# Gathering source rows once per tile of edges, into a ring read by register address

### What does this kernel compute?

```python
h = relu(layernorm(x))
q, k, v = h @ Wq + bq, h @ Wk + bk, h @ Wv + bv     # (12500, 4 heads, 32)
e = edge_attr @ We                                    # (200000, 4, 32)
kj, vj = k[src] + e, v[src] + e
alpha = einsum('ehc,ehc->eh', q[dst], kj) / sqrt(32)
ex = exp(alpha - segment_max(alpha, dst)[dst])
alpha = ex / (segment_sum(ex, dst)[dst] + 1e-16)
out = segment_sum(vj * alpha, dst) + h @ Wskip + bskip
g = gelu(gelu(out @ W1 + b1) @ W2 + b2)
return x + out + g
```

### Which lines change?

GpSimd gathers once per tile (1564 with one of padding) instead of once per item, into a ring of 16 tiles. The first stage also makes a record for each group: the blocks of its four items, the gather count that VectorE must wait for, the place of each item's tile in the ring, and its tile's number within the group's attribute load. VectorE reads these into registers, and its adds of the edge term to k and to v are split into four each, as an item's rows lie at an address from a register. TensorE's edge product is split likewise. The sum k + e goes into a buffer of its own. SyncE loads the attributes of a group with one DMA instead of four. All loops of the edge stage are unrolled.

```diff
+KNOWN = 5
+VR = LAG + 1
+HR = LAG + 3
+TR = 16
...
+        tkv = sb("tkv", [P, TR, 2 * D])
+        kq = sb("kq", [P, GI, D])
...
+        def numbers(engine, waiter, n, lo, hi, least, most):
+            j, g = n // GB, n % GB
+            waiter.wait_ge(rec_in[j % BR], 16 * (j // BR + 1))
             return nc.values_load_multi_w_load_instructions(
+                rec[0:1, j % BR, g, lo:hi], engines=[engine], min_val=least, max_val=most,
...
         def _(pool):
-            def step(turn, s):
-                n = UNR * turn + s
-                jj = s // GB
-                batch = ((erec_in[jj], 16 * (turn + 1)),) if s % GB == 0 else ()
-                wait_apart(pool, setup, (alpha_done, n - SLOTS + 1), *batch)
-                for i in range(GI):
-                    t = GI * (s % GB) + i
-                    nc.gpsimd.indirect_dma_start(
-                        out=kvr[:, s % SLOTS, i, :], out_offset=None, in_=kv_dram,
-                        in_offset=bass.IndirectOffsetOnAxis(ap=erec[:, jj, t:t + 1], axis=0)).then_inc(kv_in[s % SLOTS], 16)
+            def landed(t):
+                pool.wait_ge(tile_in[t % TR], 16 * (t // TR + 1))
+            for t in range(NTG):
+                j, u = t // BI, t % BI
+                if u == 0:
+                    pool.wait_ge(src_in[j % SR], 32 * (j // SR + 1))
+                groups = None
+                if t % 2 == 0 and t + 1 >= TR:
+                    gone = t + 1 - TR
+                    groups = nc.gpsimd.value_load(free[0:1, gone // BI % SR, gone % BI:gone % BI + 1], min_val=1, max_val=NG)
+                if t >= KNOWN:
+                    landed(t - KNOWN)
+                if groups is not None:
+                    pool.wait_ge(v_done, groups)
+                nc.gpsimd.indirect_dma_start(
+                    out=tkv[:, t % TR, :], out_offset=None, in_=kv_dram,
+                    in_offset=bass.IndirectOffsetOnAxis(ap=sidx[:, j % SR, u:u + 1], axis=0), engine_sem=issued).then_inc(tile_in[t % TR], 16)
+            for t in range(NTG - KNOWN, NTG):
+                landed(t)
+            for k in range(KNOWN + GI):
+                nc.gpsimd.memset(idle[:, k:k + 1], 0.0).then_inc(issued, 1)
...
-                    dve.wait_ge(kv_in[slot], 16 * GI * (UNR // SLOTS * turn + s // SLOTS + 1))
+                    places = numbers(EngineType.DVE, dve, n, 2 * GI, 3 * GI, 0, TR - 1)
+                    need = V.value_load(rec[0:1, j % BR, n % GB, GI:GI + 1], min_val=KNOWN + 1, max_val=NTG + KNOWN + GI)
                     dve.wait_ge(e_ps, n + 1)
-                    pe_ = p_e[:].rearrange("e (i c) -> e i c", i=GI)
-                    V.tensor_tensor(kpart, kpart, pe_, ALU.add).then_inc(k_done, 1)
+                    wait(dve, alpha_done, n)
+                    dve.wait_ge(issued, need)
+                    for i in range(GI):
+                        last = V.tensor_tensor(kq[:, i, :], tkv[:, bass.ds(places[i], 1), 0:D].rearrange("e a c -> e (a c)"),
+                                               p_e[:, i * D:(i + 1) * D], ALU.add)
+                    last.then_inc(k_done, 1)
...
-                    V.tensor_tensor(val[:, s % RING, :, :, 0:C], kvr[:, slot, :, D:2 * D].rearrange("e i (h c) -> e i h c", h=H),
-                                    p_e[:].rearrange("e (i h c) -> e i h c", i=GI, h=H), ALU.add).then_inc(v_done, 1)
+                    for i in range(GI):
+                        last = V.tensor_tensor(val[:, n % VR, i, :, 0:C],
+                                               tkv[:, bass.ds(places[i], 1), D:2 * D].rearrange("e a (h c) -> e (a h) c", h=H),
+                                               p_e[:, i * D:(i + 1) * D].rearrange("e (h c) -> e h c", h=H), ALU.add)
+                    last.then_inc(v_done, 1)
...
+                tiles = numbers(EngineType.PE, pe, n, GI + 1, 2 * GI, 0, GI - 1)
                 pe.wait_ge(at_sb, n + 1)
                 wait(pe, v_done, n)
-                T.matmul(p_e[:], at[:], we4[:].rearrange("a i c -> a (i c)"), start=True, stop=True).then_inc(e_ps, 1)
+                T.matmul(p_e[:, 0:D], at[:], we4[:, 0, :], start=True, stop=True)
+                for i in range(1, GI):
+                    last = T.matmul(p_e[:, i * D:(i + 1) * D], at[:], we4[:, bass.ds(tiles[i - 1], 1), :].rearrange("a i c -> a (i c)"),
+                                    start=True, stop=True)
+                last.then_inc(e_ps, 1)
```

More of the change, by code:

```diff
@@ L39 @@
 NG = NI // GI
-SLOTS = 4
-RING = 2 * GB
 LAG = GB + GB // 2
+NTG = NT + 1
+NTB = -(-NTG // BI)
+KNOWN = 5
+VR = LAG + 1
+HR = LAG + 3
+TR = 16
+AR = 3
+ATTR_AHEAD = 2
+SR = 7
+BR = 5
+RW = 12
 PAD = 1 << 14
@@ L137, in index_and_nodes @@
         cpx = sb("cpx", [NC, 2, 4, H, CW])
-        bti = sb("bti", [NC, P], I32)
+        tmin = sb("tmin", [P, NC], I32)
+        slot = sb("slot", [P, NC], I32)
+        slotf = sb("slotf", [P, NC])
+        lastb = sb("lastb", [P, NC], I32)
+        lasti = sb("lasti", [P, NC], I32)
+        lastg = sb("lastg", [P, NC], I32)
+        freef = sb("freef", [P, NC])
+        rect = sb("rect", [NC, P // GI, RW], I32)
+        tile0 = sb("tile0", [NC, P // GI])
+        freet = sb("freet", [NC, P], I32)
         cap = sb("cap", [1, 1])
-        erec = sb("erec", [P, NC, 4, 2 * BI], I32)
+        srct = sb("srct", [P, NC, P], I32)
+        ndlt = sb("ndlt", [P, NC, P])
         PARTS = ((0, 2), (2, 4), (4, CB))
@@ L174, in index_and_nodes @@
             MID = 4
-            TR = -(-NC // 4)
+            TQ = -(-NC // 4)
             @block.sync
@@ L422, in _ @@
                 dve.wait_ge(small_ps, 1)
-                V.tensor_copy(bti[:], p_i[0:NC, 0:P]).then_inc(small_sb, 1)
+                of = [p_r[0:NC, f, :].rearrange("c (g i) -> c g i", i=GI) for f in range(4)]
+                V.tensor_copy(tile0[:], of[1][:, :, 0]).then_inc(rec_ready, 1)
+                V.tensor_copy(rect[:, :, 0:GI], of[0]).then_inc(rec_ready, 1)
+                V.tensor_scalar(rect[:, :, GI:GI + 1], of[1][:, :, GI - 1:GI], float(KNOWN + 1), None, ALU.add).then_inc(rec_ready, 1)
+                dve.wait_ge(rec_ready, 1)
+                V.tensor_tensor(rect[:, :, GI + 1:2 * GI], of[1][:, :, 1:GI],
+                                tile0[:].unsqueeze(2).broadcast_to([NC, P // GI, GI - 1]), ALU.subtract).then_inc(rec_ready, 1)
+                V.tensor_copy(rect[:, :, 2 * GI:3 * GI], of[2]).then_inc(rec_ready, 1)
+                V.tensor_copy(freet[:], p_r[0:NC, 3, :]).then_inc(rec_ready, 1)
                 dve.wait_ge(caps, 2)
@@ L524, in _ @@
                 for which, table in ((0, si), (1, ndl[:])):
-                    for m in range(TR):
-                        bank = which * TR + m
+                    for m in range(TQ):
+                        bank = which * TQ + m
                         wait(pe, tr_sb, bank - 1)
@@ L530, in _ @@
                         last.then_inc(tr_ps, 1)
-                T.transpose(p_i[0:NC, 0:P], bf[:], ident[:]).then_inc(small_ps, 1)
+                pe.wait_ge(fields, 2)
+                for f, field in enumerate((bf, tf, slotf, freef)):
+                    last = T.transpose(p_r[0:NC, f, :], field[:], ident[:])
+                last.then_inc(small_ps, 1)
                 pe.wait_ge(cp_ready, 2)
                 for d in range(2):
-                    pe.wait_ge(small_sb, 1 + d)
+                    wait(pe, small_sb, d)
                     T.transpose(p_i[0:NC, P * (1 + d):P * (2 + d)], cp[:, d, :], ident[:]).then_inc(small_ps, 1)
@@ L578, in edges @@
         one = sb("one", [1, 1])
+        idle = sb("idle", [1, KNOWN + GI])
         cpr = sb("cpr", [1, 2, 2, H * CW])
@@ L593, in edges @@
         p_ex = p_al[:, 256:256 + P]
[L595 to L597 removed]
+        tile_in = [sem(f"tile_in{i}") for i in range(TR)]
+        attr_in = [sem(f"attr_in{i}") for i in range(AR)]
+        ndl_in = [sem(f"ndl_in{i}") for i in range(2)]
         pen_in = [sem(f"pen_in{i}") for i in range(2)]
[L599 removed]
+        src_in = [sem(f"src_in{i}") for i in range(SR)]
+        rec_in = [sem(f"rec_in{i}") for i in range(BR)]
+        issued, we_in, tail_out, setup, cleared = (sem(n) for n in ("issued", "we_in", "tail_out", "setup", "cleared"))
         at_ps, at_sb, st_ps, st_sb, sq_done, onehot_done = (sem(n) for n in ("at_ps", "at_sb", "st_ps", "st_sb", "sq_done", "onehot_done"))
@@ L609, in edges, with blocks_of, behind, draining @@
         block = ctx.enter_context(nc.Block())
-        def blocks_of(engine, n):
+        def numbers(engine, waiter, n, lo, hi, least, most):
+            j, g = n // GB, n % GB
+            waiter.wait_ge(rec_in[j % BR], 16 * (j // BR + 1))
             return nc.values_load_multi_w_load_instructions(
[L614 to L630, removed]
+                rec[0:1, j % BR, g, lo:hi], engines=[engine], min_val=least, max_val=most,
+                skip_runtime_bounds_check_because="made by the first stage within these bounds")[1]
+        def blocks_of(engine, waiter, n):
```

(206 more changed lines are left out.)

247 lines of the change are left out of this document (112 added, 135 removed).

### What does the profiler show before the change?

How to read it: one execution, slowest core, us unless ns; L and a number is a source line. 1 busy time by engine, 2 the same in 40 slices (tenths; PEclk the granted TensorE clock), 3 DMA queues, 4 the chain that set the end, 5 groups by cost and what they waited for, 6 DMA issues and landing times. The chain is left out here.

```text
span 2405.1 us, 59954 instructions
## 1 busy us (share of the span) xinstructions
PE 1883.3 (78%) x11541; PEld 1311.3 (55%) x11542; DVE 1896.5 (79%) x4847; ACT 1641.6 (68%) x5236; POOL 1708.3 (71%) x1755
## 2 busy tenths in 40 slices
PE   6777777877787778777777888787878777877869
PEld 2334555655565555555555555565556555555544
DVE  7767877887787878778877887788878787877866
ACT  4455776776677677767666776677667667776736
POOL 5327777777777777777777777777777777777714
PEclk9898999999999999999999999999999999999979
DMA  8866444444444444444444444444444444444428
GB/s 238 236 176 183 123 117 121 118 120 119 121 118 120 118 121 117 119 118 119 119 119 122 119 121 118 121 119 119 117 122 118 118 119 121 119 117 119 111 79 244
DMA packets 425639, 312.84 MB, mean 130 GB/s; under 512 B 280975, under 2 KB 370556, under 8 KB 425078
## 3 DMA queue, kind: packets, MB, share of 16 engines
q0 software_dynamic: 81984, 225.10, 32.8%
q1 hardware_dynamic: 343350, 85.12, 16.0%
HBM read 279.20 MB, written 34.48 MB: 130 GB/s over the span
## 5 line engine op out<-in xcount | busy, mean ns | idle before, releaser
L713 POOL DMA_INDIRECT kvr<-kv_rows,erec x1664 | 1614.4, 970 | 507.8 <-issue 494.7
L1009 PE MATMUL p_e<-we,at 128*128 128x512 f32 x832 | 483.3, 664 | 416.5 <-DVE val L844 413.2
L839 DVE TENSOR_TENSOR kvr<-kvr,p_e 128x512 f32<-128x512 f32 x416 | 283.9, 683 | 381.2 <-DMA kvr<-kv_rows,erec 248.1
L1020 PEld LDWEIGHTS p_qd<-qt,st 128*128 128x128 f32 x3328 | 428.7, 200 | 244.0 <-issue 243.3
L904 ACT ACTIVATE onehot<-iota_f,erec 128x128 f32<-128x128 f32 x1664 | 526.4, 389 | 8.6 <-DMA erec<-item_edges 8.6
L1020 PE MATMUL p_qd<-qt,st 128*128 x3328 | 489.1, 292 | 0.0
L1043 PE MATMUL p_ag<-wv,onehot 128*128 128x132 f32 x3280 | 462.7, 283 | 26.1 <-DVE acc L741 16.3
L741 DVE TENSOR_TENSOR acc<-acc,p_ag 128x132 f32 x1640 | 457.6, 279 | 32.2 <-PE p_ag L1043 22.3
L1043 PEld LDWEIGHTS p_ag<-wv,onehot 128*128 128x128 f32 x3280 | 416.3, 195 | 38.5 <-DVE acc L741 26.4
L933 ACT ACTIVATE wv<-val,ex 128x33 f32<-128x33 f32 x1664 | 394.7, 313 | 8.9 <-issue 8.9
L1009 PEld LDWEIGHTS p_e<-we,at 128*128 128x128 f32 x832 | 128.5, 194 | 497.0 <-issue 403.1
(11 more groups left out here) (147 smaller groups left out, 1297.4 us busy)
## 6 DMA issues: line engine op xcount, KB each, us to landing
kvr<-kv_rows,erec POOLq DMA_INDIRECT x1664
araw<-in_edge_attr_dram SPq DMA_DIRECT2D x1536, 16.0 KB
kv_rows<-nodes SPq DMA_DIRECT2D x13, 896.0 KB, 4.4
skip<-skip_rows SPq DMA_DIRECT2D x24, 256.0 KB, 3.4
x<-in_x_dram SPq DMA_DIRECT2D x24, 256.0 KB, 3.7
out_dram<-res SPq DMA_DIRECT2D x24, 256.0 KB, 2.7
skip_rows<-nodes SPq DMA_DIRECT2D x13, 448.0 KB, 5.7
xs<-in_x_dram SPq DMA_DIRECT2D x29, 128.0 KB, 3.4
```

The source lines that it names most:

```text
L713: nc.gpsimd.indirect_dma_start(out=kvr[:, s % SLOTS, i, :], out_offset=None, in_=kv_dram, in_offset=bass.IndirectOffsetOnAxis(ap=erec[:, j ...
L839: V.tensor_tensor(kpart, kpart, pe_, ALU.add).then_inc(k_done, 1)
L1009: T.matmul(p_e[:], at[:], we4[:].rearrange("a i c -> a (i c)"), start=True, stop=True).then_inc(e_ps, 1)
L1020: last = T.matmul(p_qd[:, i * P:(i + 1) * P], st[:, i, :], qt[:, bass.ds(blocks[i], 1), :].rearrange("p a d -> p (a d)"), start=True, stop ...
```

### How fast was the old version?

| | |
|---|---|
| median of three runs | 2400.79 us (2398.26 to 2402.34) |
| span of the profiled execution | 2405.1 us |
| TensorE busy | 1883.3 us (78%) |
| VectorE busy | 1896.5 us (79%) |
| ScalarE busy | 1641.6 us (68%) |
| GpSimd busy | 1708.3 us (71%) |
| mean memory traffic | 130 GB/s |

### Faster or slower?

Slower: a run takes 1.7% more time than it did.

The changed kernel took 2442.19 us (median, 2435.77 to 2443.18) beside 2400.56 us for the kernel before: ratio 1.0169, 95% interval 1.015 to 1.0187. It is slower by 1.7%, although GpSimd makes 100 gathers less.

A forecast was written before the change was run, and what follows sets the result against it. The prediction took GpSimd's gathers to bound the edge stage, with VectorE close behind after the change. It summed 2401 - 127 + 30 + 8 = 2312, plus a few for nearly equal engines: 2320 us, 8 times in 10 between 2275 and 2420.

The forecast's parts named there:

- GpSimd paced the kernel before: Edge stage: GpSimd's 1664 gathers set the pace, 2122 us in all, 5.10 us a group of four items.
- Gathering once per tile saves 127 us where GpSimd paces: GpSimd, edge stage: 1564 gathers instead of 1664 at 1.275 us each, 4.79 us a group, 127 us less.
- 30 us taken off for GpSimd's own register loads: GpSimd: a register load ahead of every second gather may cost up to 0.1 us; gain reduced by 30 us.
- 8 us for a later start: Start of edge stage: VectorE may first read when ten gathers are issued instead of four, about 8 us.
- Split adds cost 0.4 us a group: VectorE: two 512-column adds become four of 128 each, 0.8 us for 0.6 each time, plus 0.4 us a group.
- Five more register loads add some 0.4 us: VectorE, head of each step: five loads add some 0.4 us, partly under the 0.68 us reduction; 4.6 to 4.9 us a group.
- two starts 0.31 us apart: VectorE in the drain: four loads fit between the starts of an add and the next multiply, 0.31 us apart.
- The 4.1 us that the prediction started from: VectorE's own pace a group before the change: 5.1 - 1.0 = 4.1 us, then 4.5 with split adds.
- GpSimd and VectorE nearly equal: Edge stage after the change: VectorE's 4.6 to 4.9 us close to GpSimd's 4.8 to 4.9, not clearly above it.
- The strongest way to the other side: VectorE: unhidden register loads and address arithmetic cost 1 us a group, pace 5.3 us, about 2490 us; chance of slower 0.20.

### Why was the prediction wrong?

The main cause: the change made VectorE the pace of the edge stage. Its own step became 5.17 us for a group of four items, more than the 5.10 us at which GpSimd's gathers had driven the kernel, so the 100 gathers saved bought nothing. With the ring places and the gather count put in as constants instead of being loaded into VectorE's registers, and all else as changed, the kernel took 2273.0 us, against 2442.2 us with the loads and 2393.9 us for the kernel before beside it. With a fourth of the gathers left out it took 2433.6 us, so GpSimd was not what it waited for.

- **GpSimd paced the kernel before: right.** It stood 507.8 us idle between gathers, only 12.5 us of that for VectorE.
- **Gathering once per tile saves 127 us where GpSimd paces: right, but unused.** With the loads gone the kernel fell by 121 us (2393.9 to 2273.0 us), and GpSimd then took 4.78 us a group, where 4.79 was worked out.
- **30 us taken off for GpSimd's own register loads, 8 us for a later start: both too much.** Idle time before a gather was 478.3/1564 = 0.306 us with GpSimd's loads (in the changed kernel with VectorE's loads taken out, where GpSimd paces) and 507.8/1664 = 0.305 us in the kernel before, without them. VectorE's first add stood at 167.15 us after and 167.18 us before, and at 170.97 us in the kernel with VectorE's loads taken out.
- **Split adds cost 0.4 us a group: right.** VectorE's busy time over the whole run rose from 1896.5 to 2064.0 us, 0.40 us a group. The Trainium skill, "Perfetto Trace Analysis", section Optimizing Scalar/DVE Operations, gives some 125 ns of access cost for each VectorE instruction on PSUM and advises grouping into larger operations on a full engine. By that figure six more instructions are an estimated 0.75 us a group; the trace shows about half of that, and the advice holds: with adjacent adds merged, and the loads left in, the kernel took 2290.7 us.
- **Five more register loads add some 0.4 us, partly hidden under the reduction, so VectorE needs 4.6 to 4.9 us: this step failed.** The two new load instructions (one for the four places, one for the count) left 0.58 us a step uncovered on average. From the start of the reduction to the first add, the eight steps of a batch took 0.15 to 1.08 us more than with both loads taken out, compared in steps without a wait for gathers. The count made 0.44 us of the average, with its bounds checks and its wait against a register; the places made 0.14 us. The price came from two starts 0.31 us apart, with one load of four numbers between them, where an instruction of that length is otherwise followed after 0.20 us. That is the form of the load of the places, which did cost 0.11 us in a step where the add follows the reduction directly; the count has another form and cost up to 0.63 us. The cover was judged wrongly too: 0.15 us were left over in the best step of a batch, but 1.08 us where a short add follows the reduction. One term was put at nothing: the sum k + e now goes into a single buffer which the reduction reads, so the next add waits for the reduction's end. It starts 0.77 us after the reduction instead of 0.60 us, in the four steps of eight in which it follows directly. That the 0.17 us are this wait is argued from the code and these times; no run took it away. Busy 4.48 plus 0.69 us idle, both from the window of 1000 to 1200 us, makes 5.17. The 4.1 us that the prediction started from were sound: 4.14 us busy, and when its gathers were there the kernel before started the first add 0.60 us after the reduction, with its own register load fully covered.
- **GpSimd and VectorE nearly equal, so most of the gain stays: failed with it.** 4.9 against 5.17 us looks small, but the old pace of 5.10 us lay between them.
- **The strongest way to the other side named the right mechanism**, unhidden loads on VectorE, at 1 us a group (2490 us), with a chance of 0.2 for a slower kernel. On average 0.58 us a group were unhidden, 1.08 us in the worst step of a batch.

### What carries over to other kernels?

When work moves off the engine that sets the pace, add up the next engine's step in full before counting the gain: busy time and also the register loads, bounds checks and waits that the change puts at its head. Ask what cover is already used there. Here one loaded count a step cost 0.44 us on average, x 416 = 183 us of VectorE's time, more than the 127 us of gathers saved. And don't trust the look of a gap. In the changed kernel the gaps that were VectorE's own work were put down to a DMA in half of their time. That they repeated to the hundredth of a microsecond was no proof either: with the loads taken out and adjacent adds merged, VectorE did wait for gathers, and 62 of its 313 gaps were 1.39 to 1.41 us long. What settled it was leaving out a fourth of the gathers: the gap stayed, and so did the time.

### What did the hardware show that was not expected?

**Some gathers last longer, and which ones follows from VectorE's timing.** Most take 0.95 us, some 1.1 to 1.5. In the timelines between 400 and 1900 us, of the gathers that started while VectorE ran its multiply of `val` and `ex` (both inputs in SBUF), these took over 1.04 us: 55 of 75 before, 66 of 107 after, 76 of 79 with VectorE's loads taken out, 189 of 227 with loads taken out and adds merged. Of all others it was 22 of 1101, 16 of 983, 13 of 1102 and 29 of 938. These few fit the same pattern: in the three changed kernels nearly all of them started while VectorE ran one of its other instructions with both inputs in SBUF (a scan of the softmax, or the rescaling of `acc`), and in the kernel before 13 of the 22 started 0.1 us ahead of the multiply. While VectorE ran an add or multiply with one input in PSUM, or the reduction, or nothing, hardly a gather was long in any of the four. Two such meetings in the timeline of the kernel with both edits:

```profile
1001.65 0.57 DVE L891 TENSOR_TENSOR wv<-val,ex 128x396 f32<-128x396 f32 x1
1001.92 1.12 POOL L794 DMA_INDIRECT tkv<-kv_rows,sidx  x1 [0.30 <-issue]
...
1005.84 0.95 POOL L794 DMA_INDIRECT tkv<-kv_rows,sidx  x1 [0.30 <-issue]
...
1006.89 0.55 DVE L891 TENSOR_TENSOR wv<-val,ex 128x396 f32<-128x396 f32 x1
1007.09 1.18 POOL L794 DMA_INDIRECT tkv<-kv_rows,sidx  x1 [0.30 <-issue]
```

With both edits (loads out, adds merged) the meeting comes three times as often as with the loads alone taken out, 227 against 79: the gathers took 28.3 us more in all than with the loads alone taken out, and the kernel 30 us more (2302.8 and 2273.0 us). The Trainium skill, "SBUF — State Buffer", section Who interferes with whom, says that a VectorE instruction with two SBUF inputs contends with a GpSimd instruction that reads SBUF, and infers that a `tensor_tensor` doesn't hold up descriptor generation, as that needs the write side. The traces agree with the first if a gather reads its indices near its start, which no run here shows; by these counts the issue of an indirect gather isn't spared, whichever part of it is held up. That the multiply is what lengthens the gather is read from coincidence; no run took it away.

**VectorE pauses at each turn of a loop.** In the kernel before, at every 16th step, VectorE stood still for 4.3 to 5.4 us while GpSimd went on:

```profile
494.34 0.95 POOL L713 DMA_INDIRECT kvr<-kv_rows,erec  x1 [0.30 <-issue]
494.71 0.69 DVE L839 TENSOR_TENSOR kvr<-kvr,p_e 128x512 f32<-128x512 f32 x1 [4.96 <-issue]
```

VectorE made it up over the following steps (3.98 and 4.25 us from first add to first add in two of them, against a pace of 5.10), so it cost next to nothing while GpSimd paced: GpSimd waited 12.5 us for VectorE in the whole run. The unrolled kernel shows no such pause.
